# A graph network with two expert layers: row-wise bucket positions, group prefixes, and left scores by matmul

## What was changed

Positions in the edge sort are scanned within each partition's own row, with the rows' totals summed by four small matmuls, in place of a matmul pair per block. The second layer's prefixes are kept per group of eight columns. Normalisation of the value and score tiles runs on ScalarE, and the score tiles' transposes are kept for the experts. Left scores come from one-hot matmuls over all nodes' scores, with a mask for the block. The scatters are dealt out as 64, 48, 56 and 224. The value tables are stored, and the first experts' weights loaded, from SyncE's queue.

```diff
-        for key, n in (("c1", 80), ("c2", 80), ("c3", 48), ("c4", CC - 208)):
+        for key, n in (("c1", 64), ("c2", 48), ("c3", 56), ("c4", CC - 168)):
...
+            sp.dma_start(left_idx[:, 0:N], src[0:N].partition_broadcast(P)).then_inc(s("left_idx_in"), 16)
...
+            for t in range(NT):
+                sp.wait_ge(s("val_copied"), t + 1)
+                sp.dma_start(tab_val[t * P:(t + 1) * P, :], rows[:, t % 2, 0:D + HEADS]).then_inc(s(f"val_out{t % 2}"), 16)
+            load_expert(0)
+            load_expert(1)
...
-            pool.wait_ge(s("left_out"), 16)
...
-                pool.indirect_dma_start(left[:, w, q, :], None, tab_left,
-                                        bass.IndirectOffsetOnAxis(ap=ends[:, t, 1:2], axis=0)).then_inc(slot, 16)
...
+            def val_norm(t):
+                if t >= 2:
+                    act.wait_ge(s("tp_val"), t - 1)
+                act.activation(xn[:, t % 2, :], X[:, t, :], ACT.Identity, bias=shift[:, t:t + 1], scale=rstd[:, t:t + 1]).then_inc(s("xn_val"), 1)
...
+            def score_norm(t):
+                if t >= 2:
+                    act.wait_ge(s("tp_score"), t - 1)
+                act.activation(xn[:, t % 2, :], X[:, t, :], ACT.Identity, bias=shift[:, t:t + 1], scale=rstd[:, t:t + 1]).then_inc(s("xn_score"), 1)
...
-                act.copy(xTs[:, t % 2, :, :], ps[t % 2][:, 0:D].rearrange("p (k n) -> p k n", k=KT)).then_inc(s("xT_score"), 1)
+                act.copy(XT[:, :, t * P:(t + 1) * P], ps[t % 2][:, 0:D].rearrange("p (k n) -> p k n", k=KT)).then_inc(s("xT_score"), 1)
...
-                act.copy(lane_cnt.rearrange("p b c -> p c b")[:, g * 8:g * 8 + 8, :],
-                         ps[4 + g % 2][:, 0:8 * NB].rearrange("p (c b) -> p c b", b=NB)).then_inc(s("lane_kept"), 1)
+                act.copy(within[:, g, :], ps[4 + g % 2][:, 0:7 * NB]).then_inc(s("lane_kept"), 1)
+                act.copy(group_tot[:, :, g], ps[4 + g % 2][:, 7 * NB:8 * NB]).then_inc(s("lane_kept"), 1)
...
-                        mm = pe.matmul(ps[4 + g % 2][:, q * NB:(q + 1) * NB], hot_lane[g % 2][:, q // 4, :, q % 4], hot_blk[:, g * 8 + q, :], start=True, stop=True)
+                        mm = pe.matmul(ps[4 + g % 2][:, q * NB:8 * NB].rearrange("p (k b) -> p k b", b=NB), hot_lane[g % 2][:, q // 4, :, q % 4],
+                                       hot_blk[:, g * 8 + q, :].unsqueeze(1).to_broadcast([P, 8 - q, NB]), start=(q == 0), stop=(q == 7))
...
+                        if q > 0:
+                            pe.matmul(o, hot_turn[g % 2][:, q, :], within[:, g, (q - 1) * NB:q * NB], start=False, stop=False)
...
-            def block_counts(n):
...
-                pe.matmul(ps[4 + n % 2 * 2][:, 0:CC], ones_b[:], o, start=True, stop=True)
-                pe.matmul(ps[5 + n % 2 * 2][:, 0:CC], upto[:], o, start=True, stop=True).then_inc(s("block_sums"), 1)
...
+            for t in range(NB):
+                g, q = t // BIG_TILES, t % BIG_TILES
+                if g >= 4 and q == 0:
+                    pe.wait_ge(s("left_read"), g - 3)
+                mm = pe.matmul(ps[4 + g % 4][:, q * NB * HEADS:(q + 1) * NB * HEADS], left_hot[:, t * P:(t + 1) * P],
+                               left_all[:, 0:NB, :].rearrange("p t h -> p (t h)"), start=True, stop=True)
...
-                for k2 in range(KT):
-                    mm = pe.transpose(ps[t % 2][:, k2 * P:(k2 + 1) * P], xn[:, t % 2, k2 * P:(k2 + 1) * P], ident[:])
-                mm.then_inc(s("tp_moe"), 1)
...
+                ch(red(row_cnt[:], ohv, AX.X, ALU.add))
...
-                dve.tensor_tensor_scan(chunk[:, n % 2, :], ps[4 + n % 2 * 2][:, 0:CC], bz[:, 0:CC], 0.0, ALU.add, ALU.add).then_inc(s("scanned"), 1)
+                dve.tensor_tensor_scan(chunk[:, n % 2, :], ohv[:, n, :], bz[:, 0:CC], badj[:, n:n + 1], ALU.add, ALU.add).then_inc(s("scanned"), 1)
...
+                dve.copy_predicated(pos, ohv[:, n, :].bitcast(mybir.dt.uint16), chunk[:, n % 2, :]).then_inc(s("placed"), 1)
...
-                ch(tt(cnt, cnt, ohv, ALU.mult))
-                pos = chunk[:, 0, :]
-                ch(red(pos, cnt.rearrange("p b c -> p c b"), AX.X, ALU.add))
...
-                ch(dve.tensor_tensor_scan(prefix[:, 1:NB * CB + 1], flat_cnt, flat_cnt, 0.0, ALU.add, ALU.max))
+                ch(dve.tensor_tensor_scan(prefix[:, 1:NB * EG + 1], flat_tot, flat_tot, 0.0, ALU.add, ALU.max))
...
+            ch(tsc(left_idx, left_idx, LANE_MASK, None, ALU.bitwise_and))
+            ch(tsc(left_hot, left_idx, node_id[:, 0:1], None, ALU.is_equal))
+            dve.sem_inc(s("left_hots"), 1)
...
+            def left_pick(g):
+                dve.wait_ge(s("left_mm"), g + 1)
+                ch(tt(left_prod, ps[4 + g % 4][:, 0:BIG_TILES * NB * HEADS].rearrange("p (t b h) -> p t b h", b=NB, h=HEADS),
+                      blk_hot[:, g * BIG_TILES:(g + 1) * BIG_TILES, :].unsqueeze(3).to_broadcast([P, BIG_TILES, NB, HEADS]), ALU.mult))
+                dve.sem_inc(s("left_read"), 1)
+                ch(red(left[:, g * BIG_TILES:(g + 1) * BIG_TILES, :], left_prod.rearrange("p t b h -> p t h b"), AX.X, ALU.add))
...
-                tsc(xn[:, t % 2, :], X[:, t, :], mean[:, t:t + 1], rstd[:, t:t + 1], ALU.subtract, ALU.mult).then_inc(s("xn_moe"), 1)
```

More of the change, by code:

```diff
@@ L116, in graph_layers @@
         expert_of = sb("expert_of", [1, MT], I32)
-        left = sb("left", [P, 2, BIG_TILES, HEADS])
+        left = sb("left", [P, NB, HEADS])
+        left_blk = sb("left_blk", [P, NB])
         share = sb("share", [P, 2, BIG_TILES, HEADS])
@@ L122, in graph_layers @@
         ident_b = sb("ident_b", [P, P], BF16)
+        ident_h = sb("ident_h", [P, P], F16)
+        row_cnt = sb("row_cnt", [P, NB])
+        row_cnt_b = sb("row_cnt_b", [P, 2, NB], BF16)
+        shift = sb("shift", [P, NT])
         pay = sb("pay", [P, CB, EDGE])
@@ L195, in bucket_parts @@
             ohv = part(0, NB, C, dt=BF16)
-            cnt = part(NB * C // 2, NB, C)
-            assert NB * C // 2 * 3 <= 14720
+            assert NB * C // 2 <= KT * NT * P
             di, si, ti = (part(edges_at + q * C, C, dt=I32) for q in range(3))
@@ L209, in graph_layers @@
         bz = sb("bz", [P, 512])
-        prod = part(0, BIG_TILES * D)
-        mixed_v = part(BIG_TILES * D, BIG_TILES, HD)
-        rel_rows = part(0, 16, D)
[L213 to L220, removed]
+        B0 = 10752
+        prod = part(B0, BIG_TILES * D)
+        mixed_v = part(B0 + BIG_TILES * D, BIG_TILES, HD)
+        blk_hot = part(B0 + BIG_TILES * (D + HD), NB, NB)
+        left_prod = part(B0 + BIG_TILES * (D + HD) + NB * NB + 1, BIG_TILES, NB, HEADS)
+        LEFT_AT = 14720 + 9 * CC
+        left_idx = part(LEFT_AT, NB * P, dt=I32)
+        left_hot = part(LEFT_AT, NB * P)
+        assert LEFT_AT + NB * P <= ARENA - CC * ROW and B0 + BIG_TILES * (D + HD) + NB * NB + 1 + BIG_TILES * NB * HEADS <= 14720
+        rel_rows = part(0, 16, D)
+        EG = CB // 8
+        hot_blk = part(B0, CB, NB, dt=F16)
+        within = part(B0 + CB * NB // 2, EG, 7 * NB, dt=F16)
+        TOT = B0 + CB * NB // 2 + EG * 7 * NB // 2
+        group_tot = part(TOT, NB, EG)
+        PREFIX = TOT + NB * EG
+        prefix = part(PREFIX, NB * EG + 1)
+        PARTS = PREFIX + NB * EG + 2
+        pre_parts = part(PARTS, EG, 2 * NB, dt=F16)
+        SAME = PARTS + EG * NB
+        same = [part(SAME + u * 4 * P, 8, P, dt=F16) for u in range(2)]
         chosen_pre = part(SAME + 8 * P, 8, NB)
@@ L223, in graph_layers @@
         lane_b = part(LANES, CB, dt=F16)
-        blk_b = part(LANES + CB // 2, CB, dt=BF16)
+        blk_b = part(LANES + CB // 2, CB, dt=F16)
         edge_pos = part(LANES + CB, CB)
@@ L234, in ring @@
             return flat.bitcast(dt).rearrange("p (a b) -> p a b", b=b)
-        hot_lane = [quads(got[:], u * 4 * P, P, BF16) for u in range(2)]
-        hot_turn = [ring(got[:], (2 + u) * 4 * P, 8, P, BF16) for u in range(2)]
+        hot_lane = [quads(got[:], u * 4 * P, P, F16) for u in range(2)]
+        hot_turn = [ring(got[:], (2 + u) * 4 * P, 8, P, F16) for u in range(2)]
         place_lane = [quads(pay[:], u * 4 * P, P, F16) for u in range(2)]
@@ L265, in graph_layers @@
         half = KT * F0 * P
+        assert R0 == KT * NT * P and R0 + 4 * half <= B0
         w1v[0] = [part(R0 + u * 2 * half, KT, F0 * P) for u in range(2)]
@@ L355, in graph_layers @@
         C_AT, C_NEXT = {}, 0
-        for key, n in (("c1", 80), ("c2", 80), ("c3", 48), ("c4", CC - 208)):
+        for key, n in (("c1", 64), ("c2", 48), ("c3", 56), ("c4", CC - 168)):
             C_AT[key], C_NEXT = C_NEXT, C_NEXT + n
         assert C_NEXT == CC
-        STAGES = [("val", BIG_TILES * 2, 32, NB), ("c1", 16, 16, 80), ("start", 16, 16, NB), ("c2", 16, 16, 80), ("src", 16, 16, CB),
-                  ("c3", 16, 16, 48), ("sum", 16, 16, NB), ("c4", 16, 16, CC - 208), ("rel", 16, 16, TC)]
+        STAGES = [("val", BIG_TILES * 2, 16, NB), ("c1", 16, 16, 64), ("start", 16, 16, NB), ("c2", 16, 16, 48), ("src", 16, 16, CB),
```

(166 more changed lines are left out.)

42 lines of the change are left out of this document (14 added, 28 removed).

## What the kernel has to compute

```python
x = x + _L0_gnn_ref(_layernorm(x), stack([src, dst]), weight, attn_l, attn_r)
#   xt = x @ weight; for the first n edges: alpha = softmax(leaky_relu(l[src] + r[dst], 0.01)) over 4 heads
#   out = sum over heads of alpha * xt[dst], the same for every head
x = x + _L0_ffn_ref(_layernorm(x)[None], ...)
#   graph attention over 32768 other edges gives scores of 4 experts; top 2 weigh four experts' FFN
x = x + _L1_gnn_ref(_layernorm(x), edge_weight, weight, src, dst, edge_type_8)
#   transformed = einsum('ni,rio->rno', h, weight); msg = transformed[edge_type, src] * norm
#   relu(segment_sum(msg, dst))
x = x + _L1_ffn_ref(_layernorm(x)[None], ...)      # 8 experts, top 2
```

## Where the time went without the edit

| | |
|---|---|
| time, median of 3 runs | 2279.61 us (2279.02 to 2280.04) |
| profiled execution | 2279.48 us, span 2277.7 us |
| busy: PE, PEld, DVE, ACT, POOL | 1735.6, 1169.1, 1053.6, 455.9, 1349.3 us |
| mean granted TensorE clock | 0.782 of full |
| chain that ended last | POOL 46%, PE 25%, issue 15%, DVE 7%, DMA 5% |

### Profiler output for the unedited kernel

The page is one execution under the profiler, slowest core; times in us unless marked ns, Lnnn a source line. Parts: engine busy times, 40 slices in busy tenths (PEclk is TensorE's granted clock), DMA queues, the critical chain, the costliest instruction groups (busy, mean ns, idle before and its releaser), DMA issues.

```text
span 2277.7 us, 27639 instructions
## 1 busy us (share of the span) xinstructions
PE 1735.6 (76%) x7432; PEld 1169.1 (51%) x7432; DVE 1053.6 (46%) x2303; ACT 455.9 (20%) x936; POOL 1349.3 (59%) x1312
## 2 busy tenths in 40 slices
PE   3613279799999910499848889889965599999996
PEld 1413156478778710244323333334425488888885
DVE  6886889841111172756236666566665411111110
ACT  0313555332222200122100000000002133333331
POOL 0077887777777784777757777777740133333332
PEclk9855589799999965699955655665555699999998
DMA  6211000112222106364243333333352366666664
GB/s 149 56 50 16 2 3 3 51 31 62 54 62 43 44 22 190 103 215 166 85 127 105 105 105 105 106 104 106 104 106 80 123 194 195 194 192 195 193 194 130
DMA packets 200709, 237.48 MB, mean 104 GB/s; under 512 B 65309, under 2 KB 161250, under 8 KB 200322
## 3 DMA queue, kind: packets, MB, share of 16 engines
q1 hardware_dynamic: 123842, 141.22, 19.5%
q0 software_dynamic: 56592, 78.82, 15.6%
q10 hardware_dynamic: 20208, 16.62, 2.2%
HBM read 167.19 MB, written 68.25 MB: 103 GB/s over the span
## 4 chain that ended last, share of the span: by engine, by line
POOL 46%; PE 25%; issue 15%; DVE 7%; DMA 5%; ACT 0%; DVEq 0%; SPq 0%; POOLq 0%; ACTq 0%
POOL rec_c L586 17%; POOL arena L620 13%; POOL pay L602 11%; PE psum L1145 10%; PE psum L1157 10%; DMA arena<-tab_rel,arena 4%; PE psum L1111 1%; DVE arena L1504 1%; POOL tab_start L595 1%; POOL arena L608 1%; POOL left L578 1%; POOL got L576 1%; PE psum L974 1%; PE psum L1135 1%; PE psum L1010 1%
## 5 line engine op out<-in xcount | busy, mean ns | idle before, releaser
L1111 PE MATMUL psum<-arena,hot 128*128 128x256 f32 x832 | 457.8, 662 | 104.0 <-DMA arena<-tab_rel,arena 83.4
L586 POOL DMA_INDIRECT rec_c<-arena x392 | 440.0, 1122 | 119.5 <-issue 119.5
L620 POOL DMA_INDIRECT arena<-tab_rel,arena x416 | 393.3, 946 | 142.9 <-issue 106.3
L1111 PEld LDWEIGHTS psum<-arena,hot 128*128 128x128 f32 x832 | 199.2, 295 | 362.7 <-DVE hot L1550 146.7
L602 POOL DMA_INDIRECT pay<-tab_src,src_sorted x256 | 242.6, 948 | 78.0 <-issue 78.0
L642 POOL DMA_INDIRECT acc_out<-arena,slot_ids x64 | 101.9, 1592 | 283.2 <-DVE arena L1864 185.4
L1550 DVE TENSOR_SCALAR hot<-psum,arena 128x128 f32<-128x128 f32 x416 | 170.2, 410 | 179.9 <-PE psum L1111 168.7
L1145 PE MATMUL psum<-arena 128*128 128x256 f32 x1024 | 228.9, 383 | 0.8 <-ACT arena L844 0.8
L1157 PE MATMUL psum<-arena 128*128 128x256 f32 x1024 | 226.3, 380 | 0.0
L1145 PEld LDWEIGHTS psum<-arena 128*128 128x128 f32 x1024 | 196.8, 192 | 27.8 <-ACT arena L844 1.2
L1157 PEld LDWEIGHTS psum<-arena 128*128 128x128 f32 x1024 | 192.6, 191 | 24.4
(11 more groups left out here) (357 smaller groups left out, 1853.7 us busy)
## 6 DMA issues: line engine op xcount, KB each, us to landing
arena<-in_L_ffn_W SPq DMA_DIRECT2D x64, 1024.0 KB, 5.4
tab_rel<-arena SPq DMA_DIRECT2D x104, 256.0 KB, 2.4
tab_y<-arena ACTq DMA_DIRECT2D x20, 640.0 KB, 3.4
arena<-tab_y SPq DMA_DIRECT2D x20, 640.0 KB, 9.0
arena<-tab_rel,arena POOLq DMA_INDIRECT x416, 2.7
rec_c<-arena POOLq DMA_INDIRECT x392, 2.3
arena<-in_L_ffn_W SPq DMA_DIRECT2D x8, 512.0 KB, 5.7
pay<-tab_src,src_sorted POOLq DMA_INDIRECT x256, 2.4
```

The lines of the kernel that those rows point to most:

```text
L586: pool.indirect_dma_start(rec_c, bass.IndirectOffsetOnAxis(ap=pk[:, c, 3:4].bitcast(I32), axis=0), pk[:, c, :], None).then_inc(slot, 16)
L620: pool.indirect_dma_start(rel_rows[:, j % 16, :], None, tab_rel, bass.IndirectOffsetOnAxis(ap=index_rel[:, j:j + 1], axis=0)).then_inc(slo ...
L1111: pe.matmul(ps[q % 4][:, 0:D], hot[:, q % 4, :], rel_rows[:, w * 8 + q, :], start=True, stop=True).then_inc(s("rel_spread"), 1)
```

## On the chip

Run time went down by 0.96%.

The changed kernel takes 2257.88 us (median of 4 runs, 2257.17 to 2258.56) against 2279.82 us for the kernel before: ratio 0.9904, 95% interval 0.9887 to 0.9921. It is 21.9 us faster; 9 us were forecast.

What follows compares the result with a forecast made beforehand. GpSimd's stream of indirect DMAs was taken to set the end. Gains of 28, 24 and 16 less 3 and 6 give some 59 us; minus 50 for 40 scatters, about 9 us net: 2270 us, range 2256 to 2285.

Steps and rivals of the forecast that it cites:

- the second normalisation: Between the edge sort and the experts: removing the repeated normalisation (432.38 to 448.17) starts the experts 16 us earlier.
- The give-back: GpSimd's last block of scatters grows from 184 to 224; 40 more at about 1.25 us lose about 50 us.
- the gathers of left scores: On GpSimd: 25 removed, 26.7 us busy and 7.6 idle, but ahead of work waiting for VectorE, so no gain counted.
- the 28 us ahead of the mixing: Up to the start of the mixing: about 28 us earlier, new masks and 25 small matmuls deducted.
- the prefixes, "24 us": Counts and prefixes on VectorE: scan of 13.49 us shrinks to an eighth, as do the conversions behind it; 24 us gained.
- strongest way to a loss: TensorE's clock drops, value tiles and left look-ups take 10 us longer, look-up loop grows by 14: 2288 us; slower 0.13.
- the one in which ScalarE now normalises the score tiles: Between first mixing and ready node features: normalisation moved onto ScalarE costs 3 us.
- the one with seven more matmuls per look-up group: Between finished prefixes and sorted sources: seven more matmuls per look-up group cost 6 us.

## Looking back

### Why the prediction was right in its mechanism and wrong in size

**The main cause.** The kernel is faster because VectorE's and TensorE's path to the graph layer's sums became 71 us shorter (first gather of sums at 805.50 in place of 876.68 us), and it is faster by only 22 us because the last block of record scatters, which follows the 25 gathers of sums and which the relation gathers wait for, grew from 184 to 224 and took 49 us of it back. Both halves were run. With the second normalisation put back on that path alone, the time was 2274.05 us, 16.2 more, for 15.3 us of later experts. With 40 scatters moved from the last block into two waits ahead of it, and nothing else, it was 2209.86 us, 48 less. Of the 71 us, the normalisation (15.3), the look-up of left scores (8.2) and a part of the prefixes were run alone; the rest, the edge sort ahead of the mixing (19.7) and the scan with its conversions (27.6), is read from the timelines of the two kernels.

**The give-back: right.** The prediction took 40 scatters at about 1.25 us, 50 us in all; the relation gathers lost 49.3 us against the sums. The 224 scatters of the last block took 290.4 us, 1.30 apiece with the idle time between them.

**Where the gathers of left scores count: right for the kernel before, not for the changed one.** The prediction said that they lie ahead of work that waits for VectorE anyway, and gave their removal no gain. Before, the mixing did wait for VectorE. But with the gathers put back into the changed kernel in place of the matmul look-up, VectorE idled 25.00 us for them, the mixing started 8.2 us later, and the kernel took 2266.3 us, 8.4 more. So 8.2 of the 28 us ahead of the mixing come from the look-up and 19.7 from the edge sort; the sum of 28 holds, since it was counted along VectorE's work as it stands after. What was rightly left out is the gathers' own 34 us on GpSimd: had they been the price, nothing of the gain would have been left.

**The step that failed: the prefixes, "24 us".** The mechanism held and this term was too small. The prediction gave the prefixes one figure, with the scan that shrinks to an eighth and the conversions behind it as its reasons. The stretch from the ready node features to the finished prefixes fell by 33.6 us (79.73 to 46.16), and these 9.6 us are most of the 12.8 by which the forecast's sum was short (21.84 less 9).

The scan, the conversions and what follows them gave 27.6 us (35.3 before, 7.7 after). Scan and conversions alone took 31.5 us before, and seven eighths of that are 27.6: the trace of the kernel before had it, and 24 lies 3.6 below. The prediction doesn't say what it deducted.

The other 5.9 us came from the pass of one-hot counts ahead of the scan, where the prediction names no gain. It took 24.7 in place of 30.6 us, though its matmuls became wider, 25 to 200 columns in place of 25. TensorE hadn't set its pace. ScalarE had: it was busy for 29.15 of the 30.60 us, writing each group's counts to places 512 bytes apart, 1216 ns apiece in the mean. The change writes 175 of 200 columns contiguously (306 ns) and 25 group totals apart (212 ns). With the contiguous write alone, put into the kernel before, the pass fell to 21.2 us. That busy share stood in the trace before, where TensorE's idle time in the pass was put down to VectorE and to ScalarE by halves, and VectorE's to TensorE; only ScalarE had none to spare (busy us, mean ns, idle before and what ended it):

```profile
L873 PE MATMUL psum<-arena,got 128*128 128x25 bf16 x256 | 13.4, 189 | 29.9 <-DVE got L1267 14.9 <-ACT arena L746 14.9
...
L1267 DVE TENSOR_TENSOR got<-arena,iota_quad 128x1024 bf16<-128x1024 f16 x33 | 23.0, 703 | 6.0 <-PE psum L873 5.8
```

The Trainium skill, in "ScalarE: Activation LUTs", section "What ACT_TABLE_LOAD costs", gives 186 ns and 0.833 ns an element for an ACTIVATE with immediate scale and bias; an estimate from it for 200 elements, if an eviction is priced like one, is 353 ns. The trace agrees for contiguous writes (327 ns) and not for the scattered ones (1216 ns). The Trainium skill, in "SBUF — State Buffer", section "Door 1", says that consecutive accesses that fall within one 16-byte line run at full bandwidth and each that crosses to a new one pays; the two measured means agree in direction.

**The clock: not what the shorter pass needed.** The granted clock in the pass rose from 0.50, the lower of its two levels (1.2 GHz), to 0.91, which is the upper one (2.4 GHz) for most of the pass, TensorE being busy for 21.2 of 24.7 us in place of 13.4 of 30.6. But with contiguous writes and narrow matmuls the pass took 21.2 us at 0.50, less than the changed kernel at 0.91. What the changed kernel's wide matmuls would have taken at 0.50 no run shows. The prediction's strongest way to a loss, that TensorE drops to its lower clock among the value tiles and the left look-ups and costs 10 us there, isn't seen in the time: the granted clock was 0.96 from 44 to 88 us (value tiles) and fell in part, to 0.77, from 88 to 104 (look-ups), and the mixing still started 27.95 us earlier, where 28 were forecast. The two stretches of the changed kernel (bounds: length, then busy us and count on PE, PEld, DVE, ACT and POOL, then the granted clock, DMA share and GB/s):

```profile
44.00:88.00 44.00, 36.08 (x156) 25.79 (x156) 42.49 (x59) 32.01 (x105) 0.17 (x1) 0.96 0.42 117
88.00:104.00 16.00, 8.36 (x50) 8.22 (x50) 13.06 (x17) 0.00 (x0) 11.76 (x10) 0.77 0.65 212
```

**The small terms.** The stretch in which ScalarE now normalises the score tiles became 1.7 us longer (forecast 3), the one with seven more matmuls per look-up group 4.7 (forecast 6), and the second normalisation gave 15.8 (forecast 16). They add 2.4 us to the 9.6, the give-back 0.7.

### What to carry to other kernels

Where one engine issues a long stream of work in a fixed order, a shorter path elsewhere brings only what the work behind its end leaves: deal the stream's free pieces into the waits ahead, again after each change of the path (here 48 us against the change's own 22). Before pricing a stage by the engine that a change makes slower, look which engine has no idle time in it; an eviction can be it, and the layout it writes in can be its price. A gather taken off a busy queue was worth its latency on the path here (8 us), not its time on the queue (34 us).

### What the runs showed that was not expected

- A ScalarE eviction of 128x200 with neighbours written 512 bytes apart took 1216 ns in the mean (0.91 us of busy time, as evictions overlap), and 327 ns contiguously.
- One VectorE copy of 6400 bf16 elements that transposes on the way, reading 50 bytes apart, took 11.20 us, 1.75 ns an element. The kernel before multiplied 9800 elements by a mask in 10.37 us, 1.06 ns an element. No run copies the same elements in order, so how much of the difference is the layout isn't shown.
- The shorter pass didn't need a raised clock: with contiguous evictions it took 21.16 us at 0.50, its 256 narrow matmuls keeping TensorE busy for 14.26 us. What sets the changed kernel's 24.70 us, with TensorE busy for 21.20 and VectorE for 21.39 at 0.91, isn't shown.
- In the kernel before, one record scatter stood on GpSimd for 13.98 us (from 261.94), while VectorE's scan of 13.49 us ran (from 261.66). In the changed kernel the scatter that begins beside the 1.83 us scan took 2.12 us. Most scatters of the last block took 0.95 to 0.97.
